# QKV projection: first x and weight splits in pieces, first stores ahead of the second x load

### What is the reference?

```python
qkv = x @ w_qkv.T + b_qkv                     # 4096 x 1024 by 1024 x 1536
q, k, v = jnp.split(qkv, [q_dim, q_dim + kv_dim], axis=-1)
...
q = apply_rope(q, 0)                          # xr*cos - xi*sin, xr*sin + xi*cos
k = apply_rope(k, 0)
...
attn = jax.nn.softmax(scores, axis=-1)        # causal
out = jnp.einsum('bhqk,bhkd->bhqd', attn, v)
...
x = _layernorm(x + _L0_attn_ref(x, ...), axis=-1)
x = _layernorm(x + _L0_ffn_ref(x, ...), axis=-1)
```

### What does the change do?

The first x chunk is loaded and split in four pieces of two rows of tiles (512 KB each), between the two halves of the first weight block: weight, two pieces, weight, two pieces. The first pair's first 24 matmuls wait piece by piece. Weight blocks 4 to 11 are split inside the loop over pairs, two before each of the first four pairs' rotations. The loads of x chunk 1 and of the last three weight blocks are issued behind the first pair's stores, and the split of x chunk 1 stands at the fifth pair instead of the third (ScalarE) and fourth (VectorE). Bias and tables are loaded behind the first six loads. Later chunks are as they were.

```diff
--- before.py
+++ after.py
@@ -47,6 +47,7 @@
 LOWEST = -3.0e38
 FH, FD, FM = 16, 64, 256
 DMA = 16
+FIRST_PIECES = 4
 
 
 def ds(start, size):
@@ -94,6 +95,7 @@
         w_loaded = [sem(f"w_loaded{i}") for i in range(2)]
         w_hi_done = sem("w_hi_done")
         w_split = sem("w_split")
+        first_x = [sem(f"first_x{i}") for i in range(FIRST_PIECES)]
         x_loaded = sem("x_loaded")
         x_hi_done = sem("x_hi_done")
         x_split = sem("x_split")
@@ -110,6 +112,14 @@
         block = ctx.enter_context(nc.Block())
         ITER = NCH // 2
 
+        def first_piece(tile, i):
+
+            return tile[:, i * KT // FIRST_PIECES:(i + 1) * KT // FIRST_PIECES, :]
+
+        def pieces_to(c):
+
+            return FIRST_PIECES + c
+
         def rows_of(n):
 
             return slice(n % 2 * (KT // 2), (n % 2 + 1) * (KT // 2))
@@ -122,22 +132,33 @@
             def load_x(c):
                 sp.dma_start(x_in[:, :, :], x_chunks[ds(c, 1)].rearrange("c (k p) t -> p (c k) t", p=P)).then_inc(x_loaded, DMA)
 
-            sp.dma_start(bqk[:, :], bias_qk).then_inc(bias_in, DMA)
-            sp.dma_start(bv[:, :], bias_v.rearrange("(a n) -> a n", a=1).to_broadcast([P, NKV])).then_inc(bias_in, DMA)
-            load_x(0)
-            for n in range(2 * NB):
+            def load_w(n):
                 if n >= 2:
                     sp.wait_ge(w_split, n - 1)
                 sp.dma_start(w_in[:, n % 2, :, :], wqkvT[rows_of(n % 2).start * P:rows_of(n % 2).stop * P, cols_of(n)]
                              .rearrange("(k p) n -> p k n", p=P)).then_inc(w_loaded[n % 2], DMA)
+
+            def load_first(i):
+                rows = slice(i * D // FIRST_PIECES, (i + 1) * D // FIRST_PIECES)
+                sp.dma_start(first_piece(x_in, i), x_chunks[0, rows, :].rearrange("(k p) t -> p k t", p=P)).then_inc(first_x[i], DMA)
+
             sp.sem_inc(qk_stored, 4 * DMA)
             for i in range(2):
                 sp.sem_inc(v_stored[i], DMA)
+            for half in range(2):
+                load_w(half)
+                for i in range(half * FIRST_PIECES // 2, (half + 1) * FIRST_PIECES // 2):
+                    load_first(i)
+            sp.dma_start(bqk[:, :], bias_qk).then_inc(bias_in, DMA)
+            sp.dma_start(bv[:, :], bias_v.rearrange("(a n) -> a n", a=1).to_broadcast([P, NKV])).then_inc(bias_in, DMA)
+            sp.dma_start(trig[:, 0, :], cos[:, 0:CH]).then_inc(trig_loaded, DMA)
+            sp.dma_start(trig[:, 1, :], sin[:, 0:CH]).then_inc(trig_loaded, DMA)
+            for n in range(2, 2 * NB - 3):
+                load_w(n)
 
             def load_trig(c):
                 tok = (c % CPB) * CH
-                if c:
-                    sp.wait_ge(rope_mul, c * QK_PAIRS + 2)
+                sp.wait_ge(rope_mul, c * QK_PAIRS + 2)
                 sp.dma_start(trig[:, 0, :], cos[:, ds(tok, CH)]).then_inc(trig_loaded, DMA)
                 sp.dma_start(trig[:, 1, :], sin[:, ds(tok, CH)]).then_inc(trig_loaded, DMA)
 
@@ -155,25 +176,28 @@
                              .rearrange("b g p k d -> p (b g) (k d)"),
                              v_out[:, t % 2, :].rearrange("p (g d) -> p g d", d=HD)).then_inc(v_stored[t % 2], DMA)
 
-            load_trig(0)
-            sp.wait_ge(x_split, 1)
-            load_x(1)
             for c in range(NCH):
                 for j in range(QK_PAIRS - 1):
                     store_qk(c, j)
+                    if c == 0 and j == 0:
+                        load_w(2 * NB - 3)
+                        sp.wait_ge(x_split, pieces_to(0))
+                        load_x(1)
+                        load_w(2 * NB - 2)
+                        load_w(2 * NB - 1)
                 if c + 1 < NCH:
                     load_trig(c + 1)
                 for t in range(CH // P):
                     store_v(c, t)
                 store_qk(c, QK_PAIRS - 1)
                 if c + 2 < NCH:
-                    sp.wait_ge(x_split, c + 2)
+                    sp.wait_ge(x_split, pieces_to(c + 1))
                     load_x(c + 2)
 
             sp.wait_ge(qk_stored, 4 * DMA * (NCH * QK_PAIRS + 1))
             for i in range(2):
                 sp.wait_ge(v_stored[i], DMA * (NCH * 2 + 1))
-            sp.wait_ge(x_loaded, DMA * NCH)
+            sp.wait_ge(x_loaded, DMA * (NCH - 1))
 
         @block.scalar
         def _(act):
@@ -182,22 +206,29 @@
                 act.activation(w_hi[:, rows_of(n), cols_of(n)], w_in[:, n % 2, :, :], ACT.Copy).then_inc(w_hi_done, 1)
 
             def split_x(c, u):
-                act.wait_ge(x_loaded, (c + 1) * DMA)
+                act.wait_ge(x_loaded, c * DMA)
                 act.wait_ge(v_ready, c * 2)
                 act.activation(x_hi[:, u, :, :], x_in[:, :, :], ACT.Copy).then_inc(x_hi_done, 1)
 
-            split_w(0)
-            split_w(1)
-            act.wait_ge(x_loaded, DMA)
-            act.activation(x_hi[:, 0, :, :], x_in[:, :, :], ACT.Copy).then_inc(x_hi_done, 1)
-            for n in range(2, 2 * NB):
-                split_w(n)
+            def split_first(i):
+                act.wait_ge(first_x[i], DMA)
+                act.activation(first_piece(x_hi[:, 0, :, :], i), first_piece(x_in, i), ACT.Copy).then_inc(x_hi_done, 1)
+
+            for half in range(2):
+                split_w(half)
+                for i in range(half * FIRST_PIECES // 2, (half + 1) * FIRST_PIECES // 2):
+                    split_first(i)
+            split_w(2)
+            split_w(3)
             for it in range(ITER):
                 for u in range(2):
                     c = it * 2 + u
                     for j in range(QK_PAIRS):
                         n = c * QK_PAIRS + j
-                        if j == 2 and c + 1 < NCH:
+                        if n < NB - 2:
+                            split_w(2 * n + 4)
+                            split_w(2 * n + 5)
+                        if j == (2 if c else 4) and c + 1 < NCH:
                             split_x(c + 1, 1 - u)
                         act.wait_ge(rope_sum, 2 * n + 2)
                         act.wait_ge(qk_stored, (n + 1) * 4 * DMA)
@@ -227,21 +258,30 @@
                                   ALU.subtract).then_inc(w_split, 1)
 
             def split_x(c, u):
-                dve.wait_ge(x_hi_done, c + 1)
+                dve.wait_ge(x_hi_done, pieces_to(c))
                 dve.tensor_tensor(x_lo[:, u, :, :], x_in[:, :, :], x_hi[:, u, :, :].bitcast(F32), ALU.subtract).then_inc(x_split, 1)
 
-            split_w(0)
-            split_w(1)
-            split_x(0, 0)
-            for n in range(2, 2 * NB):
-                split_w(n)
+            def split_first(i):
+                dve.wait_ge(x_hi_done, i + 1)
+                dve.tensor_tensor(first_piece(x_lo[:, 0, :, :], i), first_piece(x_in, i), first_piece(x_hi[:, 0, :, :], i).bitcast(F32),
+                                  ALU.subtract).then_inc(x_split, 1)
+
+            for half in range(2):
+                split_w(half)
+                for i in range(half * FIRST_PIECES // 2, (half + 1) * FIRST_PIECES // 2):
+                    split_first(i)
+            split_w(2)
+            split_w(3)
             dve.wait_ge(bias_in, 2 * DMA)
             for it in range(ITER):
                 for u in range(2):
                     c = it * 2 + u
                     for j in range(QK_PAIRS):
                         n = c * QK_PAIRS + j
-                        if j == 3 and c + 1 < NCH:
+                        if n < NB - 2:
+                            split_w(2 * n + 4)
+                            split_w(2 * n + 5)
+                        if j == (3 if c else 4) and c + 1 < NCH:
                             split_x(c + 1, 1 - u)
                         if j == 0:
                             dve.wait_ge(trig_loaded, (c + 1) * 2 * DMA)
@@ -266,15 +306,20 @@
             for it in range(ITER):
                 for u in range(2):
                     c = it * 2 + u
-                    pe.wait_ge(x_split, c + 1)
+                    if c:
+                        pe.wait_ge(x_split, pieces_to(c))
                     for j in range(QK_PAIRS):
                         n = c * QK_PAIRS + j
-                        pe.wait_ge(w_split, 2 * (j + 1))
+                        if n:
+                            pe.wait_ge(w_split, 2 * (j + 1))
                         pe.wait_ge(rope_mul, n + 1)
                         for part in range(2):
                             cols = slice((2 * j + part) * P, (2 * j + part + 1) * P)
                             terms = [(w, x, k) for k in range(KT) for w, x in ((w_hi, x_hi), (w_hi, x_lo), (w_lo, x_hi))]
                             for i, (w, x, k) in enumerate(terms):
+                                if n == 0 and part == 0 and i % 3 == 0:
+                                    pe.wait_ge(w_split, k // (KT // 2) + 1)
+                                    pe.wait_ge(x_split, k * FIRST_PIECES // KT + 1)
```

### What does the profiler show before the change?

The page is one execution under the profiler, slowest core; times in us unless marked ns, Lnnn a source line. Parts: engine busy times, 40 slices in busy tenths (PEclk is TensorE's granted clock), DMA queues, the critical chain, the costliest instruction groups (busy, mean ns, idle before and its releaser), DMA issues. The chain is left out here.

```text
span 3484.7 us, 50518 instructions
## 1 busy us (share of the span) xinstructions
PE 3322.1 (95%) x18618; PEld 1952.8 (56%) x18618; DVE 2092.6 (60%) x4451; ACT 1644.0 (47%) x3086; POOL 2090.0 (60%) x1463
## 2 busy tenths in 40 slices
PE   6999997999999999999999999999999799996995
PEld 5888885545445545545545545545544488882442
DVE  3223224766666666666666666666665256653885
ACT  2111110556556656656656656556556321214873
POOL 2444443466767767667667667666667645541775
PEclk9999997899999999999999999999999899998997
DMA  4443445111101101101101101101100334323231
GB/s 152 130 148 111 128 119 157 38 32 44 50 25 51 50 23 53 50 23 53 50 23 53 50 23 53 50 21 56 50 18 31 119 103 150 125 98 145 97 121 73
DMA packets 157782, 256.60 MB, mean 74 GB/s; under 512 B 45824, under 2 KB 54272, under 8 KB 155744
## 3 DMA queue, kind: packets, MB, share of 16 engines
q1 hardware_dynamic: 145888, 215.61, 20.2%
q0 software_dynamic: 11648, 37.76, 3.3%
HBM read 153.70 MB, written 98.57 MB: 72 GB/s over the span
## 5 line engine op out<-in xcount | busy, mean ns | idle before, releaser
L579 ACT ACTIVATE probs<-ps_s 128x512 f32<-128x512 f32 (+3 forms) x2560 | 1204.9, 542 | 775.9 <-PE ps_s L729 705.6
L638 POOL TENSOR_TENSOR pairs<-probs 128x1024 f32<-128x1024 f32 (+2 forms) x640 | 1228.7, 1940 | 478.2 <-ACT probs L579 478.2
L665 DVE TENSOR_REDUCE part_max<-ps_m 128x1 f32<-128x512 f32 x1536 | 1000.8, 684 | 374.4 <-PE ps_m L719 374.1
L729 PE MATMUL ps_s<-q_st,k_st 98*128 98x512 f32 (+3 forms) x2560 | 984.7, 397 | 7.6 <-ACT probs L579 6.1
L719 PE MATMUL ps_m<-k_st,q_st 96*128 96x512 f32 (+3 forms) x2560 | 955.0, 395 | 32.5 <-DMA ident<-identity 21.7
L729 PEld LDWEIGHTS ps_s<-q_st,k_st 98*128 98x128 f32 x2560 | 480.9, 189 | 548.3 <-ACT probs L579 260.7
L661 DVE CUSTOM_DVE_ANT_0 scratch<-ps_m,causal 128x128 f32<-128x128 f32 (+3 forms) x1024 | 485.9, 484 | 259.6 <-PE ps_m L719 256.8
L719 PEld LDWEIGHTS ps_m<-k_st,q_st 96*128 96x128 f32 x2560 | 489.6, 192 | 231.8 <-DVE part_max L665 95.5
L740 PE MATMUL ps_o<-probs,v_st 128*32 128x512 f32 (+3 forms) x5120 | 600.9, 541 | 0.5 <-POOL probs L622 0.5
L751 PE MATMUL ps_l<-pairs,ones 128*32 128x512 f32 (+1 forms) x2560 | 306.9, 551 | 0.9 <-POOL pairs L638 0.9
L251 DVE SCALAR_TENSOR_TENSOR prod<-ps_qk,bqk,trig 128x512 f32<-128x512 f32 x160 | 109.0, 744 | 294.9 <-POOL halves L217 161.7
(11 more groups left out here) (97 smaller groups left out, 3318.8 us busy)
## 6 DMA issues: line engine op xcount, KB each, us to landing
qk_halves<-halves SPq DMA_DIRECT2D x160, 256.0 KB
q_st<-qk_halves SPq DMA_DIRECT2D x64, 512.0 KB, 4.8
x_in<-x_chunks SPq DMA_DIRECT2D x8, 2048.0 KB, 11.6
q_st<-qk_halves SPq DMA_DIRECT2D x64, 256.0 KB, 3.5
att_o<-o_sb SPq DMA_DIRECT2D x64, 256.0 KB, 2.4
x<-z SPq DMA_DIRECT2D x32, 512.0 KB, 5.6
x<-x SPq DMA_DIRECT2D x32, 512.0 KB, 6.9
att<-att_o SPq DMA_DIRECT2D x7, 2048.0 KB, 8.4
```

What stands on the lines that cost most here:

```text
L579: act.activation(probs[:, x % RING, j, off:CH], ps_s[:, n % SB, off:CH], ACT.Exp, scale=HD ** -0.5).then_inc(exp_done, 1)
L638: pool.tensor_tensor(pairs[:, x // 2 % 2, heads, off:CH], probs[:, (x - 1) % RING, heads, off:CH], probs[:, x % RING, heads, off:CH], ALU. ...
L665: dve.tensor_reduce(part_max[:, j, t, g:g + 1], ps_m[:, bank, 0:w], AX.X, ALU.max).then_inc(m_used, 1)
L729: pe.matmul(ps_s[:, n % SB, off:CH], k_st[0:ROWS + 2, p % 2, kt * P:(kt + 1) * P], q_st[0:ROWS + 2, c, j, off:CH], start=True, stop=True). ...
```

### What were the times without the change?

| what | value |
|---|---|
| median of 3 runs | 3489.07 us (3483.57 to 3490.47) |
| the profiled execution's own time | 3486.45 us |
| its span | 3484.7 us, mean granted TensorE clock 0.975 |
| TensorE busy | 3322.1 us (95%) |
| VectorE, ScalarE, GpSimd busy | 2092.6, 1644.0, 2090.0 us |
| HBM | 153.70 MB read, 98.57 MB written |

### Faster or slower?

The edit hardly moved the run time (-0.40%).

The kernel with the change took 3473.64 us (median of 6 runs, 3470.66 to 3476.30) beside 3488.75 us for the kernel before on the same chip: a ratio of 0.9960, 95% interval 0.9949 to 0.9970, or 15.1 us less. The profiled execution took 3472.32 us with a span of 3470.6, against 3486.45 and 3484.7.

The account below looks back on a forecast made before the run. TensorE was taken to bound the stage, with two waits in the projection. Gains of 12.5, 6.5 and about 2.5 us (about 21.5 together), less 3.5 us coming back, gave net 18 us: 3471 us, range 3463 to 3480.

Parts of the forecast that it names:

- the early start: First wait in the projection: x split in quarters, first pair ends near 25 instead of 37.5, 12.5 us gained.
- the give-back: Second chunk's start: x split after the fourth pair's rotation, wait and slow restart of TensorE cost 3.5 us.
- The second wait and the half clock behind it: Projection, pair 2 waiting for pair 0's products: 6.5 us wait removed, and about 2.5 us of half clock.
- The strongest case for slower: First stores beside x and weight loads: each about 10 us longer, TensorE waits over 25 us, 3497 us; chance 0.03.

### Why was the prediction right, and which term was wrong?

The prediction was 3471 us, 18 us less than before; measured were 3473.64, 15.1 less. Its two sources of gain were the real ones and its sign and range held, but two terms were wrong: the gain of the early start was set 3.3 us too low and the give-back 6.8 us too low. The two errors have opposite signs, and that they leave only some 3 us of the total is luck.

**Main cause of the outcome.** The first chunk of tokens stopped being held up in two places. Its first matmul starts at 8.5 us instead of 23.9, because half of the first weight block and a quarter of x arrive and are split ahead of the rest; and the products of the first pair no longer stand behind all twelve weight splits, which had kept TensorE idle for 6.5 us. With only the first loads and splits in pieces the kernel took 3478.5 us and began the second chunk 7.0 us earlier. There TensorE, having started early, waited 15.1 us for those products. With x in one piece and the rest kept, so that TensorE started at 20.3 us, the kernel took 3481.0 and began the second chunk 7.9 us earlier, of which 6.4 were left behind a stretch at half clock. Together they bring 14.2 us at that point, and the spans of the two profiled executions differ by 14.1.

**The early start, forecast 12.5 us: about 15.8.** It was thought that the first quarter of x is split at 10 to 11 us and the last near 16, and that the first 24 matmuls run slow and wait for pieces, so that the first pair ends near 25 us. The first quarter was split at 8.3 us and the last at 14.7, eight matmuls ran slow, the wait for a piece came to 0.4 us, and the pair ended near 21.8, against 37.5.

**The second wait and the half clock behind it, forecast 6.5 + 2.5 us.** Both are gone from where they were. The products of the first pair were done at 30.6 us, not near 28, still ahead of the third pair, which wanted them at 32.7. The 2.5 us do not quite follow from the row they were taken from: 4.93 us less 12 matmuls of 0.223 are 2.3. The trace before has these twelve from 55.07 to 60.30, 2.5 us more than at full clock.

**What comes back, forecast 3.5 us: about 10.3.** This is the step that failed. The forecast took the rotations in steps of 12.2 us, from 31 us on, so that x of the second chunk would be split near 78 us, just when TensorE wanted it. The first hi part came at 33.3, and the first two steps took 15.9 and 17.2 us, 8.7 more than two of 12.2; the split took 9.0 us from the start of the fourth hi part on, and x was split at 87.6. The forecast also saw one wait only, for x. There were three: 3.1 us for the products of the third pair, 3.3 for the last weight split, which now stands behind a rotation step, and 2.2 for x. V's matmuls ran partly at half clock and took 13.2 us instead of 11.5. The account is 15.8 + 6.5 + 2.5 - 8.6 - 1.7 = 14.5 us, and 14.2 were measured.

**Why the steps were long: order, not the x load.** The prediction named the second x load beside the first stores as what might delay the steps. Without that load the steps were still 15.3 and 17.4 us, and 3470.7 us do not separate from 3473.6. The cause shown is the order in which SyncE issues. The stores of the second pair stood behind two weight loads, which waited for splits that ScalarE and VectorE did only after a rotation step. The stores went out at 55.4 us, with the data ready at 52.7, and then shared the DMA engines with those loads. With only those two loads moved behind the stores, the step was 12.9 us: the stores went out 2.7 us sooner after their data, and the next hi part followed the first issue 1.7 us sooner. The second chunk began 5.7 us earlier, of which 4.1 were left behind a stretch at half clock, and the kernel took 3465.8 us (0.9937 of before, 0.9924 to 0.9950, against 0.9949 to 0.9970 with the change). With one other weight load moved behind the first pair's stores instead, the first step was 13.2 us in place of 15.9.

**The x split at the fifth pair was no help.** Put back to the third and fourth pair, with all else kept, it took away the 2.2 us wait and left V at full clock: the second chunk began 3.8 us earlier, and the kernel took 3467.8 us (0.9921 to 0.9955 of before). The change gains in spite of this part. The forecast laid the give-back on the wait for this split; the split's place carries a little over a third of it, and 1.6 of the 3.8 us are owed to where the half clock fell, which was not forecast and which one trace shows.

**The strongest case for slower** needed each first store to take 10 us longer. The two long steps together were 8.7 us longer than usual, and TensorE waited 8.6 us in all, where 25 would have been needed.

Not tried: both reorderings and the early x split in one kernel. What is left of the first step above 12.2 us (1.0 us with the weight load behind the stores) was not followed up.

### What carries over to other kernels?

An early start of the bounding engine is worth only what the next stage can follow: 15.4 us of start became 7.0 while the first products stayed behind the weight splits. When work is moved in between steps of a loop with one output buffer, put the loads that wait for something behind the stores that free the buffer, because a queue that issues in program order holds a ready store behind a load that is not: here stores ready at 52.7 us went out at 55.4. Work out each step of such a loop with the new neighbours in it; the step of the old trace (12.2 us) was 17.2 in the new order.

### What did the runs show of the hardware?

Moving a wait can move the half clock to where it costs nothing. After 3.1 us of idleness TensorE restarted at full clock for the fifth pair and, after 3.3 more a pair later, ran 1.3 us at full clock and then about 3 us at half, inside V, which cost 1.7 us. In three traces with waits of 3.3, 3.5 and 4.0 us ahead of V, V took 13.2 to 13.3 us, against 11.5 before. With the x split back at the third and fourth pair TensorE waited 3.6 us ahead of the fifth pair and then ran 5.6 us at a clock of 0.52, where the time was hidden behind the weight split that V waits for. Why the clock fell at once there and not after 3.1 us is not shown.

Where VectorE and GpSimd both read SBUF, the one that starts second is held up. Two weight lo parts took 2.53 us together with GpSimd idle and 3.72 when they started 0.9 us into a GpSimd subtraction that had 1.5 us left. In the kernel before, a GpSimd subtraction of 1.28 us took 5.40, from 76.22 to 81.62, while VectorE's split of x ran from 76.06 until 80.47. The Trainium skill, page "SBUF — State Buffer", section "Who interferes with whom", says that a VectorE instruction with two inputs in SBUF contends with a GpSimd instruction that reads SBUF, and that issue order decides which of the two is blocked. By that rule the traces agree: 80.47 + 1.28 is 81.75, and the weight lo parts are 1.2 us longer where 1.5 us were left.
